# One VectorE operation of a chunk pipeline moved from the next step to the end of its own step

## The diff under test

The normalisation of chunk r = t-4 now stands as the last VectorE operation of step t. Before, the same operation on the same chunk stood in step t+1, behind the first nine taps. It still waits for the same `rstd`. Operation, operands and semaphores are the same, and no other engine's program is changed.

```diff
                 if on(t):
                     taps(t, par, 0)
-                c, p = t - 5, 1 - par
-                if on(c):
-
-                    wait(dve, q_rstd, 2 * c + 2)
-                    dve.tensor_scalar(u_res[p], u_res[p], mv[:, c, 0:1], rstd[:, c:c + 1], ALU.subtract,
-                                      ALU.mult).then_inc(q_x1, 1)
                 c, p = t - 1, 1 - par
                 if on(c):
 
                     wait(dve, q_bc, c + 1)
...
                     wait(dve, q_sd, c + 1)
                     dve.tensor_tensor(state[p], bank[4][:, :].rearrange("p (h d) -> p h d", h=NH), sdec[p],
                                       ALU.add).then_inc(q_s, 1)
+                if on(r):
+
+                    wait(dve, q_rstd, 2 * r + 2)
+                    dve.tensor_scalar(u_res[p], u_res[p], mv[:, r, 0:1], rstd[:, r:r + 1], ALU.subtract,
+                                      ALU.mult).then_inc(q_x1, 1)
```

## The program it belongs to

```python
# u: (2, 2048, 256); d_inner 512, 8 heads of 64, state 128, 8 experts of 1024
def mamba(u):
    zxbcdt = u @ in_proj_w
    z, xBC, dt = split(zxbcdt); dt = softplus(dt + dt_bias)
    conv = sum(xp[:, i:i + L, :] * cw[i] for i in range(4)) + conv_bias
    xBC = conv * sigmoid(conv); x, B, C = split(xBC)
    y = ssd(x * dt, -exp(A_log) * dt, B, C) + D_param * x
    y = y * silu(z)
    y = y * rsqrt(mean(y ** 2) + EPS) * norm_weight
    return y @ out_proj_w
x = layernorm(u + mamba(u))           # (x - mean) / sqrt(var + eps)
out = layernorm(x + moe(x))           # each token by its one expert
```

## The kernel as it stood

| | before |
|---|---|
| median of 3 runs | 785.88 us |
| profiled execution's own time | 787.44 us |
| span of the profile | 785.6 us |
| PE, DVE, ACT, POOL busy | 711.9, 531.7, 414.9, 430.7 us |
| the normalisation, L949 | 32 times, median 408 ns, from 110.8 to 448.4 us |
| start of POOL L409 in three successive steps | 294.83, 306.26, 317.82 us |
| waits in the window 120 to 440 us, POOL L409 for ACT L812 | 54.9 us, 27 times |
| the same, ACT L835 for PE L647 | 50.1 us, 28 times |
| the same, ACT L817 for DVE L955 | 13.7 us, 27 times |
| the same, DVE L939 for ACT L749 | 3.7 us, 13 times |
| the same, DVE L949 for POOL L441 | 2.1 us, 4 times |

### Profiler output for the unedited kernel

One profiled execution on the slowest core, in us unless ns is written; L12 is line 12 of the kernel. 1 busy time (PEld: TensorE's weight loads), 2 busy tenths in 40 slices (PEclk: granted clock), 3 DMA queues, 4 the chain that ended last, 5 costly groups with the idle time before them and its releaser, 6 DMA issues. The chain is left out here.

```text
span 785.6 us, 15102 instructions
## 1 busy us (share of the span) xinstructions
PE 711.9 (91%) x5124; PEld 587.4 (75%) x5124; DVE 531.7 (68%) x1428; ACT 414.9 (53%) x957; POOL 430.7 (55%) x471
## 2 busy tenths in 40 slices
PE   5977899999999999999999225999999999999993
PEld 4865677777777777777775224999999999999992
DVE  1276999999999999999997485344444444444441
ACT  1238778877877877787784100434333333433330
POOL 0014787787787778778776126144445444444422
PEclk9979999999999999999999755999999999999997
DMA  8209300000001300020000811011111111111100
GB/s 260 84 1 319 110 15 28 15 28 29 21 21 30 129 19 28 28 75 23 28 21 28 301 55 41 14 40 32 35 41 34 33 40 41 30 40 36 35 2 0
DMA packets 30669, 42.97 MB, mean 55 GB/s; under 512 B 4638, under 2 KB 25762, under 8 KB 30467
## 3 DMA queue, kind: packets, MB, share of 16 engines
q1 hardware_dynamic: 16354, 15.92, 6.3%
q10 hardware_dynamic: 10496, 16.78, 6.2%
q0 software_dynamic: 3744, 9.31, 3.9%
HBM read 33.61 MB, written 9.31 MB: 55 GB/s over the span
## 5 line engine op out<-in xcount | busy, mean ns | idle before, releaser
L939 DVE SCALAR_TENSOR_TENSOR arena<-bank,arena 128x128 f32<-128x128 f32 x576 | 154.4, 343 | 13.0 <-ACT arena L749 11.3
L419 POOL TENSOR_TENSOR one_pass<-arena 128x1024 fp32r<-128x1024 f32 x64 | 120.0, 1894 | 54.1 <-ACT arena L763 54.1
L700 PE MATMUL bank<-arena 128*128 128x128 f32 x1248 | 148.5, 277 | 0.3 <-issue 0.3
L700 PEld LDWEIGHTS bank<-arena 128*128 128x128 f32 x1248 | 145.2, 195 | 0.7 <-issue 0.6
L712 PE MATMUL bank<-arena 128*128 x624 | 141.0, 379 | 0.0
L865 ACT ACTIVATE arena<-bank,arena 128x128 f32<-128x128 f32 x312 | 89.2, 369 | 85.3 <-PE bank L700 85.3
L712 PEld LDWEIGHTS bank<-arena 128*128 128x128 f32 x624 | 115.6, 190 | 14.1
L525 PEld LDWEIGHTS bank<-arena 128*128 128x128 f32 x768 | 94.8, 196 | 17.8 <-issue 14.5
L525 PE MATMUL bank<-arena 128*128 128x131 f32 x768 | 95.8, 282 | 2.8 <-DVE arena L939 2.8
L1142 DVE TENSOR_TENSOR arena<-bank,arena 128x256 f32<-128x256 f32 x39 | 16.6, 425 | 117.2 <-PE bank L712 117.2
L480 POOL TENSOR_SCALAR arena<-arena 128x1 f32<-128x1 f32 x39 | 8.9, 229 | 138.9 <-DVE arena L1151 138.9
(11 more groups left out here) (170 smaller groups left out, 1204.7 us busy)
## 6 DMA issues: line engine op xcount, KB each, us to landing
arena<-in_L_ffn_W ACTq DMA_DIRECT2D x16, 1024.0 KB, 7.7
arena<-in_L_attn_u SPq DMA_DIRECT2D x16, 256.0 KB, 6.0
arena<-in_L_attn_u SPq DMA_DIRECT2D x32, 128.0 KB, 2.1
x_rows<-arena SPq DMA_DIRECT2D x32, 128.0 KB, 1.7
arena<-in_L_attn_in_proj_w SPq DMA_DIRECT2D x1, 1280.0 KB, 10.9
arena<-in_L_ffn_b SPq DMA_DIRECT2D x1, 1024.0 KB, 4.6
arena<-x_rows,arena POOLq DMA_INDIRECT x39, 3.4
out<-arena POOLq DMA_INDIRECT x39, 2.5
```

Of the source, the lines that this page charges most:

```text
L419: pool.tensor_tensor(ub[part], heads(values_, c, P), masks[:, M_LE, :].unsqueeze(1) .broadcast_to([P, NH, P]), ALU.mult).then_inc(q_ub, 1)
L700: mm = pe.matmul(bank[(1, 6)[p] + m // 4][:, (m % 4) * P:(m % 4 + 1) * P], w1_cur[p][:, k, m * P:(m + 1) * P], xgT[p][:, k, :], start=(k = ...
L939: dve.scalar_tensor_tensor(out=cv[p][:, m, :], in0=conv_in(m, k, P), scalar=cw_sb[:, m, k:k + 1], in1=cv[p][:, m, :], op0=ALU.mult, op1=AL ...
```

## A guess before measuring

The prediction took VectorE and TensorE both to be full in the Mamba stage. A step growing by 0.13 to 0.15 us over 28 full steps adds 4 us to 785.5 us, so it predicted 790.0 us, range 785.3 to 800.0 us.

## On the chip

The edit cost 0.81% of the run time.

The changed kernel takes 793.54 us, the median of 6 runs (790.50 to 795.39), against 786.52 us for the kernel before in the same series. The ratio is 1.0081, with a 95% interval of 1.0063 to 1.0098: slower by 0.81%, which is 6.4 us of 786.5; the two medians differ by 7.0 us. The profiled execution took 791.95 us, its span 790.2 us.

A forecast was written before the change was run, and what follows sets the result against it.

The forecast's parts named there:

- The stall: VectorE ahead of the moved normalisation: asks for `rstd` at 303.49, gets it at 304.24, stands still about 0.75 us.
- a shift paid once: Mamba stage: most of the taps' 0.94 us delay is paid once, as GpSimd's schedule does not hang directly on VectorE.
- the forecast's 17 us: Bad case: a stall paid in full in each step, 28 x 0.61 = 17 us, giving 803 us.
- just in time for their masks: TensorE's y products: masks end 0.61 us late at 308.56, and the products start at 308.63.
- held about 0.4 us: TensorE's state product: its dt-scaled inputs would end at 311.49, while it started at 311.11 before.
- about three steps later: Delay returns through y products, ScalarE and GpSimd to `rstd`: 0.4 / 3 = 0.13 to 0.15 us per step.
- The direction: Whole kernel: slower by over 0.3%, chance 0.67; within 0.3%, 0.27; faster by over 0.3%, 0.06.

## Looking back

### Why the prediction came out right, and where it was off

**The cause.** Moving the normalisation to the end of its own step made VectorE wait there for `rstd`, the inverse standard deviation, which GpSimd, in its program order, makes only after its long products and after the RMS factor. That wait, and not the new place of the work, cost the time. With GpSimd alone changed, so that it makes `rstd` ahead of the RMS factor, and the normalisation still in its new place, the kernel took 785.3 us, 1.0001 times the kernel before. With the normalisation in its old place and only the wait added, it took 799.6 us. The change itself gave 793.5 us from 786.5 (ratio 1.0081, interval 1.0063 to 1.0098).

**The stall.** The prediction took the end of GpSimd's `rstd` (304.24 us), the time at which VectorE would ask for it (303.49), and expected about 0.75 us of standing still in each step, most of it a shift paid once. Measured it is 0.80 us in one step and 0.16 us in the next, 0.48 on average. VectorE idled some 0.14 to 0.29 us per step at that point before, for ScalarE, and so the net is near 0.26 us, about what a step grew (0.25). That the stall isn't paid in full was right: in full, the forecast's 17 us would have come.

**Where TensorE is held.** It said that the y products would be just in time for their masks, and that the state product would be held about 0.4 us by the dt-scaled inputs of VectorE. The first was nearly so: in most of the long steps the y products began right behind the masks (324.24 and 324.18 us) and about 0.1 us late, 2.01 us after the start of the products ahead of them, and not 1.88. The second held in kind, but in every second step alone. There the state product starts 1.03 us after the start of the products ahead of it, and 0.44 us where nothing holds it: a hold of 0.59 us, of which TensorE stood idle 0.40 to 0.43. The kernel before had this hold already, with 0.21 us in every second step. The prediction took TensorE to work without gaps, as it does in the one step that it read. It also left out the 0.21 us from the end of VectorE's result to the start of the product. What the change added was 0.38 us at the state product and 0.13 us at the y products in two steps, and a pair of steps grew by 0.50 us. That the hold of the state product sets the length of the step was shown by making those inputs ahead of the second nine taps: the hold went, that of the kernel before too, and the kernel with the change took 783.8 us in place of 793.5. That is 2.4 us below the kernel before in the same series, so the 9.7 us are not the loss alone.

**The step that was mis-sized.** The prediction let the 0.4 us come back "about three steps later", through the y products of the next step, ScalarE and GpSimd, and so divided by three: 0.13 to 0.15 us per step, 4 us in all, 790.0 us. The way back is shorter. Behind the state product come the next conv products, and ScalarE's conv channels wait for the first of them; GpSimd hangs on ScalarE's copy behind those. The loop closes after two steps: from `rstd` at 319.82 to `rstd` at 343.29 us, 23.47 us, where a pair of steps took 22.99 before. Half of the difference is 0.24 to 0.25 us per step, and 27 steps make 6.5 to 6.8 us, where 6.4 us were measured by the ratio and 7.0 by the medians. The divisor is most of the miss: the forecast's own 0.4 us over two steps would give 0.20 us per step and 5.6 us in 28. The rest is the delay itself: 0.50 us in every second step, and not 0.4. The direction, the range and the kind of mechanism held; the growth per step was 0.25 and not 0.14 us.

**The durations inside the loop are not constants.** The forecast took GpSimd's time up to `rstd` as fixed. It was 9.45 us in the long steps with the change and 9.15 us with the dt-scaled inputs made early, for the same operations. A 128x1 operation took 0.19 us when it began beside VectorE's statistics and 0.57 us when it began beside a VectorE product of two SBUF tiles (317.21 to 317.78 us, the product from 317.06 to 317.74): it ended when the product did. The other way round, the normalisation took 0.94 us and not 0.41 when a GpSimd product had begun 0.25 us before it.

The Trainium skill, "SBUF — State Buffer", section "Who interferes with whom", says that VectorE and GpSimd share a port pair, that a VectorE instruction with two SBUF inputs, or one such as `tensor_scalar` in a two-port mode, contends with GpSimd for it, and that the one that comes second blocks entirely. The traces agree in both directions, with 0.57 against 0.19 us and 0.94 against 0.41 us: the GpSimd operation ended 0.04 us after VectorE's product, the normalisation 0.15 us after GpSimd's. In which mode the normalisation ran, no run here shows.

### What to carry to other kernels

An operation moved ahead of an engine's long block of work may have to wait for its input although it did not wait in its old place, and an off-path engine's late small result then enters the path. Before moving it, compare when the consumer would ask with when the producer's program order delivers, and see whether the producer can deliver sooner: here two pairs of tiny GpSimd operations in the other order were worth the whole loss. To price a wait in a kernel whose steps overlap, follow the delay until it comes back to the same instruction and divide by the steps in between: here neither the whole stall nor nothing was paid, and of two ways back the shorter one counted. Then check the sum at the fullest engine: its holds, before and after, should add up to what the steps grew by. Read as many steps as the pattern has, since a hold can stand in every second one.

### What the runs showed of the hardware that was not expected

- Two added GpSimd operations of 128x1 (0.57 us together) lengthened GpSimd's part of the loop by only 0.20 us, since the shift took another small operation out of VectorE's way (0.57 to 0.19 us). A padding experiment has to be read by the lengths in its trace, not by what was put in.
- A wait added alone cost 13.4 us, twice as much as the same wait together with the moved operation (7.0 us). The trace puts the difference down to the unmoved operation, which the wait pushed onto a GpSimd product.
- The rhythm of the pipeline can have a period of more than one step: pairs of 11.40 and 11.59 us before, 11.92 and 11.57 after, triples of about 11.50, 11.49 and 11.36 with `rstd` made ahead of the RMS factor, and equal steps of 11.84 us with the two added GpSimd operations and of 11.37 us with the early dt-scaled inputs. A single step of such a timeline is no measure of the step.
